# A second order of background items, and the first unit's maxima over 1024 columns, in a two-layer transformer block on one core

## The chip, the core and the metric

The kernel runs on one core of a Trainium2 chip. The metric is device time in microseconds (us), from the launch of the program to its end. A core has five engines with their own in-order instruction queues: TensorE (PE, matmuls; its weight loads are listed as PEld), VectorE (DVE), ScalarE (ACT), GpSimd (POOL) and SyncE (SP, which issues most DMAs here). They meet through semaphores.

## The reference

Activations x are 4 batches of 128 tokens of width 128; a context holds 4 x 2048 tokens. Two layers follow each other, and each has three parts, with a layer norm ahead and a residual around each:

- cross-attention with 16 heads of width 8: softmax(q k^T / sqrt(8)) v over 2048 context tokens, in layer 1 with a mask;
- self-attention over the 128 tokens, with rotary positions and a fixed mask (layer 1: one shared key and value head, causal);
- a mixture of 8 experts with the top two chosen, plus shared experts (GELU in layer 0, gated SiLU in layer 1).

Most of the work is the two cross-attentions: 4 x 16 x 128 x 2048 scores each, with a true maximum taken ahead of each exponential.

## The kernel before

Scores are computed in bf16 from splits of the float32 numbers: three bf16 parts of q and k are stacked along the contraction dimension (96 rows, `qst` and `kst`, the latter lying in `big`), so that one bf16 matmul gives a float32-like product. Stacking k takes DMAs that SP issues (`stack_k`, L1674), six a pair of heads; stacking q takes small matmuls (`xstack`, L706) that ACT or DVE copy into `qst`.

**Units.** A unit (n, half) is 8 heads of one batch of one cross-attention; n runs 0 to 3 in layer 0 and 4 to 7 in layer 1. A unit goes through 16 key tiles (kt). For each, PE computes scores transposed (`score`, L732) into one of two 1024-column PSUM tiles `pS`, ACT takes exp (L1039), and two or three tiles later PE multiplies by the values into `pO` (`pv`, L743). Between the scores PE also computes the *next* unit's scores in the other orientation, 512 columns at a time (`max`, L690), only for DVE to take the row maxima (L1324, in layer 1 L1326). These chunks go through a ring of three one-bank PSUM tiles (`pT`, `pT`, `pX`), which most background work shares. When all 32 chunks are done, DVE combines and negates them (`xmax`, L1331 to L1339), PE turns them (`xshift`, L698), DVE spreads them into spare contraction rows of `qst` (L1346), and the scores of that unit may start.

**The opening.** Unit (0, 0) has nobody ahead to hide its maxima. They stand in the opening, 32 chunks of 512 columns, with small dummy matmuls (`warm`, L646, written to the scores tile) between them. The `xstack` items are mixed in.

**The order.** One list, `PLAN`, holds all steps: `OPENING`, the units of layer 0, `MIDDLE` (experts of layer 0, self-attention of the last batches), the units of layer 1, `ENDING`. Each engine's program walks this list and emits its own part of each item, so the list sets the order of every queue, and only the order among one engine's own items matters. `AFTER` says behind which step of a unit a background item stands. Items that the texts below name: `key`/`split` (a quarter of a batch's keys projected, split on DVE or POOL), `xturn`, `xback`, `xout` (end of a cross-attention), `stats`, `apply`, `turn` (layer norm), `amax`, `aneg`, `ashift`, `attend`, `apv`, `aturn`, `aback`, `aout` (self-attention), `route`, `gt` (router: a chain of some 20 small DVE instructions with one exponential on ACT in it; in layer 0 PE then turns the gates), `mask` (mask bits to a bias, L1314), `up`, `down` (experts).

A ring hands out tiles in the order of claims, so PE waits at a claim until the tile's last reader is done, and everything behind it in PE's queue waits too:

```
def claim(self, key):

    i, k = self.n, len(self.tiles)
    self.n += 1
    self.at[key] = i
    return self.tiles[i % k], self.ready[i % k], (self.free[i % k], i // k)
```

Of the kernel before, what the change touches and what calls it, by code (L numbers as in the profile page):

```python
# [1799 lines left out]
```

## Time and profile before

| | |
|---|---|
| median of 3 runs | 822.3 us (821.35, 822.3, 832.6) |
| the profiled execution's own time | 817.58 us |
| its span, first to last instruction | 815.7 us |
| mean granted TensorE clock | 0.973 of full |
| busy: PE, DVE, ACT, POOL | 93%, 73%, 55%, 13% |
| stages in the span | opening 0 to 49 us, layer 0's units to 298, middle to 433, layer 1's units to 717, ending to 816 |

Busy is the time with an instruction in flight. PE's matmuls are pipelined and their ends are modelled, so 93% is not 93% of PE's peak. The last column of a timeline row, in square brackets, is the idle time of the engine just before the instruction, with what ended it.

### The profile page before, as it was taken

What the parts mean: (1) busy time and instruction counts of PE and PEld (TensorE: products, weight loads), DVE (VectorE), ACT (ScalarE), POOL (GpSimd) and SP (SyncE); (2) the same over time, 40 slices, a digit from 0 to 9 for tenths busy, and PEclk for the clock granted to TensorE, in tenths of its full rate; (3) what the DMA queues carried; (4) which work ended last, traced back from release to release, by engine and by line L of the source; (5) the groups of instructions that cost most, each with busy time, mean ns of one, the idle gap of its engine ahead of it and who ended that gap; (6) DMA issues with size and microseconds to landing.
All of it is one profiled execution on the core that took longest, in us unless ns stands there. A gap on an engine that the chain in (4) does not pass through costs nothing.

```text
span 815.7 us, 20476 instructions
## 1 busy us (share of the span) xinstructions
PE 754.7 (93%) x8219; PEld 481.5 (59%) x8219; DVE 593.3 (73%) x1491; ACT 450.0 (55%) x633; POOL 105.6 (13%) x116
## 2 busy tenths in 40 slices
PE   8889999999999999985998999999999999988788
PEld 4225665655565866672774556556556666655566
DVE  6898889889879555445579977887798786366645
ACT  4326676675575774654543556655645645735332
POOL 3702011011100013305103000300211000010000
PEclk9989999999999999997998999999999999999969
DMA  6742513505442000361005500262064300000000
GB/s 238 152 80 46 95 21 63 95 2 86 72 151 95 2 13 1 58 124 45 1 1 92 117 2 2 52 121 38 2 116 67 115 21 3 2 1 2 1 7 8
DMA packets 17088, 45.05 MB, mean 55 GB/s; under 512 B 6923, under 2 KB 7819, under 8 KB 16139
## 3 DMA queue, kind: packets, MB, share of 16 engines
q1 hardware_dynamic: 14979, 35.59, 21.9%
q0 software_dynamic: 1152, 4.19, 1.9%
q10 hardware_dynamic: 864, 3.96, 1.3%
q8 instruction: 66, 1.08, 0.6%
q14 instruction: 27, 0.22, 0.1%
HBM read 18.30 MB, written 0.26 MB: 23 GB/s over the span
## 4 chain that ended last, share of the span: by engine, by line
PE 73%; DVE 15%; issue 4%; ACT 4%; DMA 1%; POOL 1%; SPq 0%; DVEq 0%; ACTq 0%; POOLq 0%
PE pO L743 13%; PE pS L732 12%; PE pT L690 8%; PE pS L728 6%; PE pX L690 4%; DVE mx L1324 3%; PE pS L859 3%; PE pT L651 3%; PE pT L875 3%; PE pT L678 2%; PE pT L706 2%; PE pT L903 2%; DVE qst L1346 2%; PE pS L892 2%; DVE pT L1326 1%
## 5 line engine op out<-in xcount | busy, mean ns | idle before, releaser
L1039 ACT ACTIVATE p_sb<-pS 128x1024 f32<-128x1024 f32 x136 | 138.1, 1023 | 108.1 <-PE pS L732 105.4
L732 PE MATMUL pS<-qst,big 128*128 128x256 bf16 x1024 | 193.8, 273 | 0.2 <-DVEq L1359 0.2
L732 PEld LDWEIGHTS pS<-qst,big 128*128 128x128 bf16 x1024 | 95.9, 98 | 89.1 <-issue 20.7
L690 PE MATMUL pT<-big,qst 96*128 96x512 bf16 x341 | 132.1, 389 | 7.7 <-DVE mx L1324 3.0
L1326 DVE CUSTOM_DVE_ANT_0 pT<-pT,mbf 128x512 f32<-128x512 f32 x170 | 117.0, 706 | 30.6 <-PE pT L690 28.8
L1324 DVE TENSOR_REDUCE mx<-pT 128x1 f32<-128x512 f32 x171 | 112.7, 684 | 16.3 <-PE pT L690 14.2
L728 PE MATMUL pS<-identb,mbf 128*128 128x512 bf16 x256 | 98.2, 384 | 0.0
L1039 ACT ACTIVATE ctx_sb<-pS 128x1024 f32<-128x1024 f32 x64 | 65.5, 1024 | 46.7 <-PE pS L732 46.6
L1039 ACT ACTIVATE mbf<-pS 128x1024 f32<-128x1024 f32 x64 | 63.9, 1023 | 25.9 <-PE pS L732 25.6
L1326 DVE CUSTOM_DVE_ANT_0 pX<-pX,mbf 128x512 f32<-128x512 f32 x86 | 60.6, 705 | 13.2 <-PE pX L690 12.9
L743 PE MATMUL pO<-p_sb,v_sb 128*9 128x128 f32 x2048 | 68.0, 273 | 0.0
L690 PE MATMUL pX<-big,qst 96*128 96x512 bf16 x171 | 66.4, 389 | 1.0 <-DVE qst L1346 0.4
L1324 DVE TENSOR_REDUCE mx<-pX 128x1 f32<-128x512 f32 x85 | 58.1, 684 | 8.9 <-PE pX L690 8.3
L743 PEld LDWEIGHTS pO<-p_sb,v_sb 128*9 128x9 f32 x2048 | 49.6, 90 | 17.8 <-issue 16.8
L690 PEld LDWEIGHTS pT<-big,qst 96*128 96x128 bf16 x341 | 32.9, 97 | 29.3 <-issue 6.6
L1601 POOL TENSOR_TENSOR kf<-kf,kp 128x512 f32<-128x512 f32 x14 | 16.2, 1155 | 242.3 <-ACT kf L1012 242.1
L859 PE MATMUL pS<-xnt,big 128*128 128x256 f32 x144 | 43.0, 397 | 3.6 <-ACT ctx_sb L1124 1.4
L1135 ACT ACTIVATE ctx_sb<-pS 88x256 f32<-88x256 f32 x40 | 15.1, 379 | 42.1 <-PE pS L892 37.2
L1326 DVE DVE_READ_ACCUMULATOR2_ANT mx<- 128x1 f32 x256 | 35.7, 139 | 0.1
L743 PE MATMUL pO<-ctx_sb,v_sb 128*9 128x128 f32 x1024 | 34.4, 273 | 0.0
L728 PEld LDWEIGHTS pS<-identb,mbf 128*128 128x128 bf16 x256 | 25.3, 99 | 15.3 <-issue 12.4
L743 PE MATMUL pO<-mbf,v_sb 128*9 128x128 f32 x1024 | 34.2, 273 | 0.0
(274 smaller groups left out, 1183.4 us busy)
## 6 DMA issues: line engine op xcount, KB each, us to landing
big<-kp SPq DMA_DIRECT2D x384, 64.0 KB, 2.4
mraw<-in_mask POOLq DMA_DIRECT2D x8, 512.0 KB, 5.4
ctx_sb<-in_ctxt ACTq DMA_DIRECT2D x3, 1024.0 KB, 6.9
big<-in_w1t SPq DMA_DIRECT2D x1, 2304.0 KB
big<-in_w2t SPq DMA_DIRECT2D x1, 2304.0 KB
big<-in_wgu SPq DMA_DIRECT2D x1, 1760.0 KB
ctx_sb<-in_ctxt SPq DMA_DIRECT2D x4, 256.0 KB, 6.1
big<-in_wd SPq DMA_DIRECT2D x1, 880.0 KB
```

The lines of the kernel that those rows point to most:

```text
L651: mm_(tile[:, cols], w, rhs, start=True, stop=True).then_inc(ready, 1)
L678: ins = mm_(tile[:, i * 128:(i + 1) * 128], ctx_sb[:, a:a + 128], wx("wv"), start=True, stop=True)
L690: mm_(tile[:, :], qst[0:SHIFT, b, p, h % 2, :], kst[kst_no(n, half)][0:SHIFT, pair, kc * 512:(kc + 1) * 512], start=True, stop=True).then_ ...
L706: ins = mm_(tile[lo:lo + 32, cols], pick[:, how, p, :, :], parts[:, part, cols], start=(i == 0), stop=(i == len(terms) - 1))
L728: mm_(o, mb[:, n % 2, k], identb[:, None, :].to_broadcast([128, 4, 128]), start=True, stop=False, skip_group_check=True)
L732: ins = mm_(o[:, i * 256:(i + 1) * 256], kst[kst_no(n, half)][:, p, k], qst[:, b, half * PU + p, :, :], start=(layer == 0), stop=True, ski ...
L743: ins = mm_(out[32 * j:32 * j + VW, (g0 + g) * 128:(g0 + g + 1) * 128], vt[:, 4 * (g0 + g) + j, :], p[:, i, (4 * g + j) * 128:(4 * g + j + ...
L859: mm_(tile[:, 0:256], w1_sb[:, ORDER0[i], k * 128:(k + 1) * 128], xnt[:, columns(FG[0][g])], start=True, stop=True)\
L875: ins = mm_(tile[:, j * 128:(j + 1) * 128], hid0[g][i % 2][:, k, j * T:(j + 1) * T], w2_sb[:, ORDER0[i] * C0 + k, :], start=(j == 0 and k ...
L1039: nc.scalar.activation(p[:, i, :], tile[:, :], ACT.Exp).then_inc(free, 1)
L1324: v.tensor_reduce(mx[:, h, kc:kc + 1], tile[:, :], AX.X, ALU.max).then_inc(free, 1)
L1326: v.tensor_tensor_reduce(tile[:, :], tile[:, :], mb[:, n % 2, kc * 512:(kc + 1) * 512], 1.0, -3e38, ALU.add, ALU.max, mx[:, h, kc:kc + 1]) ...
```

## The change

First, the maxima of unit (0, 0). A new item `wide` computes two 512-column products into one two-bank scores tile, and DVE reduces its 1024 columns with one instruction: 16 reductions in place of 32, through the ring of the two `pS` tiles in place of the three one-bank tiles. `xmax` then reduces 16 partial maxima. The `warm` matmuls write to `pO`, and there are 20 single ones in place of 25. Second, background items stand elsewhere in the list; apart from the maxima and the `warm` items the two lists hold the same items. On ACT and DVE nearly all moves pass one to three neighbours; POOL's queue differs in one place (`mload` 2), SP's in none. The diff, cut to the parts that are spoken of:

```
 OPENING = [
...
-    ('xstack', 0, 3), ('max', 0, 0, 0, 0), ('xstack', 0, 4), ('max', 0, 0, 0, 1), ('warm', 1), ('max', 0, 0, 0, 2), ('warm', 1), ('max', 0, 0, 0, 3),
-    ('xstack', 0, 5), ('max', 0, 0, 1, 0), ('warm', 1), ('max', 0, 0, 1, 1), ('warm', 1), ('max', 0, 0, 1, 2), ('xstack', 0, 6), ('max', 0, 0, 1, 3),
...
-    ('warm', 1), ('max', 0, 0, 7, 0), ('warm', 1), ('max', 0, 0, 7, 1), ('max', 0, 0, 7, 2), ('max', 0, 0, 7, 3), ('xmax', 0, 0), ('xshift', 0, 0),
+    ('xstack', 0, 3), ('wide', 0, 0), ('xstack', 0, 4),  ('warm', 1), ('wide', 0, 1), ('warm', 1), 
+    ('xstack', 0, 5), ('wide', 1, 0), ('warm', 1), ('wide', 1, 1), ('xstack', 0, 6), 
+    ('warm', 1), ('wide', 2, 0), ('warm', 1),  ('xstack', 0, 7), ('wide', 2, 1), ('warm', 1), 
+    ('warm', 1), ('wide', 3, 0), ('warm', 1), ('wide', 3, 1), ('warm', 1), 
...
+    ('warm', 1), ('wide', 7, 0), ('warm', 1),  ('wide', 7, 1),  ('xmax', 0, 0), ('xshift', 0, 0),
...
-                tile = pX if n == WARM[0] else pS[0]
+                tile = pX if n == WARM[0] else pO
...
+            def wide(h, j):
+
+                pair = h // 2
+                if j == 0 and h % 2 == 0:
+                    pe.wait_ge(kst_loaded[pair], 16 * NKD)
+                    pe.wait_ge(*tiles.emptied(("xstack", 0, pair)))
+                tile, ready, free = scores.claim(("wide", h, j))
+                pe.wait_ge(*free)
+                for i in range(2):
+                    k = slice((2 * j + i) * 512, (2 * j + i + 1) * 512)
+                    ins = mm_(tile[:, i * 512:(i + 1) * 512], qst[0:SHIFT, 0, pair, h % 2, :], kst[kst_no(0, 0)][0:SHIFT, pair, k],
+                              start=True, stop=True)
+                ins.then_inc(ready, 1)
...
+            def wide(h, j):
+                tile, full, free = scores.full(("wide", h, j))
+                dve.wait_ge(*full)
+                v.tensor_reduce(mx[:, h, j:j + 1], tile[:, :], AX.X, ALU.max).then_inc(free, 1)
+
             def x_max(n, half):
+                first = (n, half) == (0, 0)
                 for i in range(2):
-                    dve.wait_ge(*tiles.emptied(("max", n, half, HU - 1, KC - 2 + i)))
-                do(v.tensor_reduce(mm[:, 0:HU], mx[:, :, :], AX.X, ALU.max))
+                    last = scores.emptied(("wide", HU - 1, i)) if first else tiles.emptied(("max", n, half, HU - 1, KC - 2 + i))
+                    dve.wait_ge(*last)
+                do(v.tensor_reduce(mm[:, 0:HU], mx[:, :, 0:2] if first else mx[:, :, :], AX.X, ALU.max))
```

The order, in the places that are spoken of (`AFTER`, then `MIDDLE`, then `ENDING`):

```
-    ('pv', 0, 0, 3): [('split', 1, 2), ('key', 1, 3)],
-    ('max', 0, 1, 4, 3): [('split', 1, 3)],
+    ('score', 0, 0, 5, 1): [('split', 1, 2), ('key', 1, 3), ('split', 1, 3)],
...
-    ('max', 2, 1, 4, 3): [('xback', 1)],
+    ('max', 2, 1, 5, 0): [('xback', 1)],
...
-    ('pv', 7, 1, 1): [('attend', 1, 1, 0), ('ak', 4), ('swapq', 4)],
+    ('pv', 7, 1, 1): [('aq', 4), ('attend', 1, 1, 0), ('attend', 1, 1, 1), ('ak', 4), ('swapq', 4), ('av', 4)],
...
-    ('score', 7, 1, 12, 1): [('apply', ('f', 1, 0)), ('stq', 4, 3), ('stq', 4, 4)],
-    ('pv', 7, 1, 11): [('turn', ('f', 1, 0)), ('stq', 4, 5)],
-    ('score', 7, 1, 14, 0): [('stq', 4, 6)],
+    ('score', 7, 1, 12, 1): [('stq', 4, 3), ('stq', 4, 4), ('stq', 4, 5)],
+    ('score', 7, 1, 14, 0): [('apply', ('f', 1, 0)), ('turn', ('f', 1, 0)), ('stq', 4, 6)],
     ('score', 7, 1, 14, 1): [('route', 1, 0)],
...
-    ('up0', 0, 1, 3), ('stk', 1, 6), ('swapq', 2), ('up0', 0, 2, 0), ('up0', 0, 2, 1), ('down0', 0, 1, 0), ('down0', 0, 1, 1), ('stk', 1, 7),
-    ('amax', 0, 2, 0), ('amax', 0, 2, 1), ('av', 2), ('swapk', 2), ('up0', 0, 2, 2), ('key', 4, 0), ('amax', 0, 2, 2), ('amax', 0, 2, 3),
+    ('up0', 0, 2, 0), ('up0', 0, 2, 1), ('down0', 0, 1, 0), ('down0', 0, 1, 1), ('up0', 0, 2, 2), ('stk', 1, 7), ('av', 2), ('swapk', 2),
+    ('stq', 2, 0), ('key', 4, 0), ('amax', 0, 2, 0), ('amax', 0, 2, 1), ('amax', 0, 2, 2), ('amax', 0, 2, 3), ('up0', 0, 2, 3), ('up0', 0, 3, 0),
...
-    ('up0', 1, 0, 1), ('up0', 1, 0, 2), ('up0', 1, 0, 3), ('up0', 1, 1, 0), ('turn', ('x', 1)), ('key', 5, 0), ('mask', 0, 1), ('xq', 1),
-    ('key', 5, 1), ('up0', 1, 1, 1), ('xstack', 1, 0), ('fill', 'ones', 0), ('xstack', 1, 1), ('route', 0, 1), ('mload', 2), ('split', 5, 0),
-    ('key', 5, 2), ('split', 5, 1), ('gt', 1), ('key', 5, 3), ('down0', 1, 0, 2), ('split', 5, 2), ('down0', 1, 0, 3), ('xstack', 1, 2),
+    ('turn', ('x', 1)), ('key', 5, 0), ('xq', 1), ('key', 5, 1), ('mask', 0, 1), ('fill', 'ones', 0), ('route', 0, 1), ('split', 5, 0),
+    ('xstack', 1, 0), ('xstack', 1, 1), ('key', 5, 2), ('gt', 1), ('split', 5, 1), ('key', 5, 3), ('mload', 2), ('xstack', 1, 2), ('xstack', 1, 3),
...
-    ('take', 7), ('xturn', 7), ('up1', 0, 0, 0), ('up1', 0, 0, 1), ('stk', 4, 0), ('xback', 7), ('xout', 7), ('amax', 1, 2, 0), ('stats', ('a', 5)),
-    ('up1', 0, 1, 0), ('up1', 0, 1, 1), ('apply', ('a', 5)), ('turn', ('a', 5)), ('down1', 0, 1), ('aq', 5), ('amax', 1, 2, 1), ('up1', 0, 2, 0),
+    ('xturn', 7), ('up1', 0, 0, 0), ('up1', 0, 0, 1), ('xback', 7), ('xout', 7), ('stats', ('a', 5)), ('amax', 1, 2, 0), ('up1', 0, 1, 0),
+    ('up1', 0, 1, 1), ('apply', ('a', 5)), ('amax', 1, 2, 1), ('turn', ('a', 5)), ('down1', 0, 1), ('aq', 5), ('ak', 5), ('up1', 0, 2, 0),
...
-    ('up1', 0, 7, 0), ('up1', 0, 7, 1), ('down1', 0, 6), ('up1', 0, 8, 0), ('ashift', 1, 3), ('up1', 0, 8, 1), ('attend', 1, 3, 0),
-    ('attend', 1, 3, 1), ('down1', 0, 7), ('up1', 0, 9, 0), ('up1', 0, 9, 1), ('apv', 1, 3), ('aturn', 1, 3), ('down1', 0, 8), ('aback', 1, 3),
-    ('down1', 0, 9), ('aout', 1, 3), ('stats', ('f', 1, 1)), ('apply', ('f', 1, 1)), ('turn', ('f', 1, 1)), ('fin', 1, 0), ('up1', 1, 0, 0),
+    ('up1', 0, 7, 1), ('down1', 0, 6), ('ashift', 1, 3), ('up1', 0, 8, 0), ('up1', 0, 8, 1), ('attend', 1, 3, 0), ('attend', 1, 3, 1),
+    ('aout', 1, 2), ('down1', 0, 7), ('up1', 0, 9, 0), ('up1', 0, 9, 1), ('apv', 1, 3), ('aturn', 1, 3), ('aback', 1, 3), ('aout', 1, 3),
+    ('stats', ('f', 1, 1)), ('apply', ('f', 1, 1)), ('down1', 0, 8), ('down1', 0, 9), ('fin', 1, 0), ('turn', ('f', 1, 1)), ('up1', 1, 0, 0),
```

## Rows read from the trace of the kernel before

**Rows 1.** The page, parts 1 and 4: busy time, and the chain that ended last.
```profile
PE 754.7 (93%) x8219; PEld 481.5 (59%) x8219; DVE 593.3 (73%) x1491; ACT 450.0 (55%) x633; POOL 105.6 (13%) x116
...
PE 73%; DVE 15%; issue 4%; ACT 4%; DMA 1%; POOL 1%; SPq 0%; DVEq 0%; ACTq 0%; POOLq 0%
```

**Rows 2.** Windows: PE, PEld, DVE, ACT, POOL busy us, granted PE clock, DMA.
```profile
36.00:38.00 2.00, 2.00 (x7) 0.53 (x6) 2.00 (x5) 0.00 (x0) 0.58 (x1) 1.00 0.73 107
...
50.00:52.00 2.00, 1.43 (x3) 0.31 (x3) 1.85 (x4) 0.00 (x0) 0.00 (x0) 0.50 0.67 127
...
380.00:382.00 2.00, 0.00 (x0) 0.00 (x0) 1.79 (x7) 0.00 (x0) 1.86 (x3) 0.50 0.00 0
...
778.00:780.00 2.00, 2.00 (x8) 1.60 (x8) 0.87 (x4) 1.62 (x3) 0.00 (x0) 0.50 0.00 0
...
788.00:790.00 2.00, 2.00 (x11) 1.84 (x10) 0.23 (x1) 0.00 (x0) 0.00 (x0) 0.50 0.00 0
```

**Rows 3.** Timeline of the opening: start us, length us, instruction, [idle before].
```profile
25.89 0.68 DVE L1324 TENSOR_REDUCE mx<-pT 128x1 f32<-128x512 f32 x1
...
28.39 0.61 PE L706 MATMUL pX<-qp,pick 128*32 128x512 bf16 x4
...
36.18 0.39 PE L690 MATMUL pT<-big,qst 96*128 96x512 bf16 x1
36.50 0.38 PE L646 MATMUL pS<-mhalf 128*8 128x512 bf16 x1
...
47.28 0.68 DVE L1324 TENSOR_REDUCE mx<-pX 128x1 f32<-128x512 f32 x1
...
48.80 0.22 PE L698 MATMUL pT<-identb,mneg 128*32 128x128 bf16 x1 [2.22 <-DVE mneg L1333]
```

**Rows 4.** DVE's groups by line and shape: busy us, mean ns, idle before.
```profile
L1324 DVE TENSOR_REDUCE mx<-pT 128x1 f32<-128x512 f32 x171 | 112.7, 684 | 16.3 <-PE pT L690 14.2 <-DVE qtmp L1273 0.2 <-DVE qf L1275 0.2
...
L1339 DVE TENSOR_REDUCE mm<-mx 128x8 f32<-128x32 f32 x16 | 3.0, 186 | 1.7
```

**Rows 5.** The page, part 5: exponentials on ACT.
```profile
L1039 ACT ACTIVATE p_sb<-pS 128x1024 f32<-128x1024 f32 x136 | 138.1, 1023 | 108.1 <-PE pS L732 105.4
```

**Rows 6.** Timeline of PE: waits in layer 0's units and the middle.
```profile
77.50 0.39 PE L690 MATMUL pT<-big,qst 96*128 96x512 bf16 x1 [0.82 <-DMA big<-kp]
...
182.25 0.33 PE L783 MATMUL pT<-cst,on_t 128*128 128x128 f32 x1 [0.48 <-ACT kf L1012]
...
314.56 0.38 PE L810 MATMUL pT<-keepb,identb 128*128 128x512 bf16 x1 [0.99 <-DVE mbf L1264]
```

**Rows 7.** Timeline of the middle: the second router of layer 0.
```profile
370.09 0.69 DVE L1314 TENSOR_SCALAR mbf<-mraw 128x1024 bf16<-128x1024 int32 x1
...
373.94 0.77 DVE L1231 TENSOR_TENSOR qp<-qf,qp 128x256 bf16<-128x256 f32 x1
...
376.04 0.16 DVE L1426 TENSOR_REDUCE r1c<-pT 128x2 f32<-128x16 f32 x1
...
376.31 1.28 ACT L1104 ACT_TABLE_LOAD   x1
...
377.61 0.22 ACT L1104 ACTIVATE kf<-kf 128x16 f32<-128x16 f32 x1
...
383.60 1.01 PE L849 MATMUL pX<-cst,gates 128*9 128x128 f32 x4 [6.45 <-DVE gates L1455]
```

**Rows 8.** Timeline of the ending: three of PE's waits.
```profile
724.29 0.42 DVE L1500 TENSOR_TENSOR ctx_sb<-ctx_sb,pT 88x256 f32<-88x256 f32 x1 [0.31 <-DVE ctx_sb L1500]
...
725.44 0.30 PE L634 MATMUL pX<-cst,xn 128*128 128x128 f32 x1 [1.47 <-DVE xn L1209]
...
762.24 0.38 PE L826 MATMUL pS<-identb,keepb 128*128 128x512 bf16 x1 [1.11 <-issue]
...
772.10 0.61 DVE L1475 SCALAR_TENSOR_TENSOR mbf<-pX,gates,mbf 128x128 f32<-128x128 f32 x2 [0.59 <-PE pX L903]
...
775.42 0.49 PE L634 MATMUL pT<-cst,xn 128*128 128x128 f32 x2 [3.13 <-DVE xn L1209]
```

More of the change, by code:

```diff
@@ L230 @@
     ('score', 3, 1, 15, 1): [('stq', 1, 7)],
-    ('pv', 3, 1, 14): [('fill', 'ka3', 0)],
-    ('pv', 4, 0, 1): [('fin', 0, 1), ('stats', ('x', 2))],
-    ('pv', 4, 0, 3): [('apply', ('x', 2))],
+    ('pv', 3, 1, 14): [('take', 3), ('stk', 1, 0)],
+    ('max', 4, 1, 0, 1): [('exp table',)],
+    ('max', 4, 1, 3, 1): [('fin', 0, 1)],
+    ('pv', 4, 0, 0): [('stats', ('x', 2))],
+    ('score', 4, 0, 5, 1): [('apply', ('x', 2))],
     ('max', 4, 1, 4, 3): [('mask', 1, 0), ('mload', 3)],
@@ L242 @@
     ('pv', 4, 0, 13): [('xstack', 2, 5)],
-    ('max', 5, 0, 1, 3): [('xstack', 2, 6)],
-    ('pv', 4, 0, 15): [('xstack', 2, 7)],
+    ('pv', 4, 0, 14): [('xstack', 2, 6), ('xstack', 2, 7)],
     ('max', 5, 0, 6, 3): [('val', 5, 0)],
     ('xmax', 5, 0): [('val', 5, 1)],
-    ('xshift', 5, 0): [('val', 5, 2)],
-    ('pv', 4, 1, 13): [('val', 5, 3)],
+    ('max', 5, 1, 0, 3): [('val', 5, 2)],
+    ('max', 5, 1, 1, 1): [('val', 5, 3)],
     ('max', 5, 1, 1, 3): [('key', 6, 0)],
-    ('pv', 4, 1, 15): [('take', 4), ('split', 6, 0), ('key', 6, 1)],
@@ L251 @@
-    ('max', 5, 1, 2, 3): [('split', 6, 1)],
+    ('max', 5, 1, 2, 2): [('take', 4)],
+    ('max', 5, 1, 2, 3): [('split', 6, 0), ('key', 6, 1)],
+    ('score', 5, 0, 3, 0): [('split', 6, 1)],
     ('pv', 5, 0, 1): [('xturn', 4)],
     ('max', 5, 1, 3, 3): [('key', 6, 2)],
-    ('pv', 5, 0, 3): [('split', 6, 2), ('key', 6, 3)],
-    ('max', 5, 1, 4, 3): [('xback', 4), ('split', 6, 3), ('mask', 2, 0), ('mload', 5)],
-    ('pv', 5, 0, 7): [('xout', 4)],
-    ('pv', 5, 0, 9): [('mask', 2, 1), ('mload', 6)],
@@ L258 @@
-    ('max', 6, 0, 6, 3): [('val', 6, 0)],
-    ('xmax', 6, 0): [('val', 6, 1)],
-    ('xshift', 6, 0): [('val', 6, 2)],
-    ('pv', 5, 1, 13): [('val', 6, 3)],
+    ('pv', 5, 0, 2): [('split', 6, 2)],
+    ('pv', 5, 0, 3): [('key', 6, 3)],
+    ('score', 5, 0, 6, 1): [('split', 6, 3)],
+    ('score', 5, 0, 7, 1): [('xback', 4), ('mask', 2, 0)],
+    ('pv', 5, 0, 5): [('mload', 5)],
+    ('max', 5, 1, 6, 3): [('xout', 4)],
+    ('score', 5, 0, 11, 1): [('mask', 2, 1)],
+    ('pv', 5, 0, 9): [('mload', 6)],
@@ L267 @@
     ('pv', 6, 0, 3): [('split', 7, 2), ('key', 7, 3)],
[L268 to L269 removed]
+    ('score', 6, 0, 7, 1): [('xback', 5), ('split', 7, 3), ('mask', 3, 0)],
+    ('score', 6, 0, 9, 0): [('mload', 7)],
     ('score', 6, 0, 9, 1): [('xout', 5)],
[L271 to L273 removed]
+    ('max', 6, 1, 7, 1): [('mask', 3, 1), ('stats', ('a', 3))],
@@ L274 @@
+    ('max', 6, 1, 7, 3): [('mload', 8), ('apply', ('a', 3))],
     ('pv', 6, 0, 13): [('turn', ('a', 3))],
@@ L298 @@
-    ('pv', 7, 0, 11): [('amax', 1, 1, 1), ('apply', ('a', 4))],
-    ('xshift', 7, 1): [('amax', 1, 1, 2), ('attend', 1, 0, 0)],
-    ('pv', 7, 0, 13): [('amax', 1, 1, 3), ('aneg', 1, 1), ('attend', 1, 0, 1), ('turn', ('a', 4))],
-    ('score', 7, 1, 0, 1): [('aq', 4)],
+    ('xmax', 7, 1): [('amax', 1, 1, 0)],
+    ('score', 7, 0, 13, 1): [('ashift', 1, 0), ('amax', 1, 1, 1)],
+    ('pv', 7, 0, 11): [('apply', ('a', 4))],
+    ('score', 7, 0, 14, 1): [('amax', 1, 1, 2), ('attend', 1, 0, 0)],
+    ('pv', 7, 0, 13): [('amax', 1, 1, 3), ('aneg', 1, 1), ('attend', 1, 0, 1)],
```

179 lines of the change are left out of this document (92 added, 87 removed), and 31 rows, old and new, of the table MIDDLE.

## The prediction

> **What bounds the kernel now.** I read the page first. PE is busy 93% of the span and the chain that ended last runs 73% of its length on PE, 15% on DVE [rows 1]. So an item that only moves gains nothing where PE is full; its matmuls are done either way. A gain is a PE wait that goes, or PE time spent at half clock that goes. The windows show where PE is not the limit: in the opening DVE is busy all of 36 to 38 us, around 380 us PE does nothing for two whole microseconds, and at 50, 380, 778 and 788 us the granted clock is 0.50, the lower level of 1.2 GHz [rows 2]. Then I took the timeline of each such place and looked at the bracket ahead of PE's instruction: it names the wait and its length. The sum below is one term per bracket that the new list touches.
>
> **Opening.** The 32 reductions run from 25.89 to 47.28 + 0.68 = 47.96 us, 22.1 us [rows 3]. PE keeps that pace: a 512-column matmul and the next start 0.32 us apart (36.18, 36.50), so a chunk with one dummy takes 0.64 [rows 3]. The trace has no reduction over 1024 columns. Over 512 it takes 0.684 us, over 32 0.186, so a column costs (684 - 186) / 480 = 1.04 ns and 1024 take 0.684 + 0.531 = 1.215 us [rows 4]; 16 of them 19.4 us. Ahead of that DVE waits for PE in the first pairs: between the first six stand four `xstack` of 0.61 us each [rows 3], so four pairs take about 0.64 + 0.61 + 0.32 = 1.57 us, 0.35 over DVE's 1.215, and the one lighter pair between them wins back a part; I take 0.9 us. Together 20.3 in place of 22.1: **-1.8**. Bounds: two halves' price, 16 x 2 x 0.684 = 21.9, is a gain of 0.2 or, with the 0.9, a loss of 0.7; the column rate alone, 16 x 1.06 + 0.9 = 17.9, a gain of 4.2. The slope through two rows of the same instruction is nearest. Rounded out: -4.2 to +0.7. The four `xstack` copies no longer share the maxima's ring, which costs nothing: ACT and DVE do them beside PE. PE's wait ahead of `xshift`, 2.22 us now [rows 3], becomes about 0.5 us longer, since DVE ends with two long reductions, but that lies inside the 16 reductions counted. The shorter combining reduction is below 0.1.
>
> The Trainium skill, page "VectorE: DVE Perf Modes", section on the TRN2 errata, prices a VectorE read from PSUM at 120 cycles plus one for each element at 0.96 GHz. An estimate from it is 0.66 us for 512 columns (the row has 0.684) and 1.19 for 1024, and by the page alone the 16 pairs of reductions would save 2.0 us before PE's part.
>
> **Layer 0's units.** `key` (1, 3) and its split stand one `pv` pair earlier, so SP's stacking DMAs behind them start earlier; the wait of 0.82 us for them [rows 6] goes: **-0.8** (0 to -0.8). `xback` 1 moves one chunk down, and its wait of 0.48 [rows 6] mostly with it: **-0.4** (0 to -0.5). The other moves there pass one or two neighbours while PE is full; I cost them at nothing, covered by PE's own queue.
>
> **Middle.** `amax` (0, 2) followed directly on the last `stk`, whose copy it needs: 0.99 us [rows 6]. Four items now stand between: **-0.9** (0 to -1.0).
>
> `gt` 1 waits 6.45 us for the router's gates [rows 7], the longest wait of PE. Two things move ahead of it. On DVE the router's chain started at 376.04; its new predecessors are the split of q, which ends at 373.94 + 0.77 = 374.71, and the mask of 0.69 [rows 7], which stood ahead of the split before: start 375.40, 0.6 earlier, provided the projection arrives as now. On ACT the exponential's table load ran at 376.31 for 1.28 us, right behind the copy of `xstack` (1, 1), and held the exponential until 377.61 [rows 7]; the new list has that copy behind the router, so ACT is free from the keys' copies on and the load lies ahead of DVE's result: 1.2 earlier. The two add to 1.8; I take **-1.6**, as the chain shares DVE with other work. Bounds: 0 (the split is delayed by as much) to -1.9. Of the 6.45 some 4.8 stay, so PE still falls to half clock there [rows 2].
>
> The Trainium skill, page "ScalarE: Activation LUTs", section "What ACT_TABLE_LOAD costs", adds a drain of 1.38 us to the load's 1.28. By that rule the step would give about 3.2 us. The trace speaks against it here: the activation starts 0.02 us behind the load's end [rows 7].
>
> **Ending.** `turn` of norm (a, 5) waits 1.47 us [rows 8]. The statistics go ahead of a reduction on DVE, but `apply` still stands behind the gated product that ends at 724.71 [rows 8], so only the `amax` put between is won, about 0.6: **-0.6** (-0.3 to -1.4). `attend` (1, 3, 0) waits 1.11 for the shift [rows 8], which now passes one such product of 0.42 and its wait on DVE: **-0.6** (0 to -1.1). The last norm of the attention waits 3.13 [rows 8]. The two `down` that PE had inside that chain move into its wait; but as the chain is one of latencies, the gain is only what DVE did in it for them, the weighing of 0.61 at 772.10 and its link [rows 8]: **-0.7** (0 to -1.2).
>
> **New waits.** Two are plain in the list. In unit (7, 1) both `attend` of batch 1 stand together, so the scores behind them wait for an exponential of 1.02 us [rows 5], half hidden by other matmuls: +0.5. `turn` (f, 1, 0) now stands one score ahead of its router, so that waits for ACT's copy behind an exponential: +0.5. Together **+1.0** (0 to +2.0, both in full). Each removed wait also sends PE into the next one; what comes there isn't in the trace, see the first rival.
>
> **Sum.** -1.8 - 0.8 - 0.4 - 0.9 - 1.6 - 0.6 - 0.6 - 0.7 + 1.0 = -6.4, of which the order gives -4.6. The profiled execution took 817.6 us (span 815.7), so 811.2 on its footing. The median of the runs shown lies 4.7 above it; with the same distance the median becomes **815.9 us**.
>
> **Rivals.**
> 1. *The waits only move.* PE's queue is in order, and a wait taken away there is paid at the next claim of a tile. For it: 15% of the chain is DVE [rows 1]. Against: the brackets of rows 6 to 8 belong to chains that start ahead of the wait and get a head start. Only the opening gains: 815.8, median 820.5.
> 2. *The opening gives nothing*: with two tiles in place of three DVE waits for each pair's second matmul. For it: a pair needs 0.64 us of PE. Against: DVE spends 1.2 on the other tile meanwhile. 813.0, median 817.7.
> 3. *The end keeps its clock.* In the windows at 778 and 788 us PE is full at 1.2 GHz, after waits [rows 2]. With `down` in the wait of 3.13 the clock may stay up, which saves half of what PE spends there at the lower level: 2 us for the two windows, and I take twice that, 4 us, as each stands for a longer stretch. Against: the router's wait behind it stays. 807.2, median 811.9.
> 4. *The opening falls to 1.2 GHz*, the slower side. PE ran at 1.00 there with one dummy to each chunk [rows 2, 3]; now there are 20 for 32 products, and PE waits in longer pieces. Then 52 matmuls take 512 / 1.2 GHz = 0.43 us each, 22.2, and the four `xstack` about 4: PE paces the opening at 26.2, the last reduction ends near 25.9 + 26.2 + 1.2 = 53.3, which is 5.3 later than now. With the order's -4.6 that is 818.3, slower than before by 0.7, median 823.0; it decides where the low clock holds for nearly all of the opening. Against: DVE's pace asks for about the same columns in a microsecond as now.
>
> The Trainium skill, page "TensorE: Matmul & The Clock Gate", "What's actually happening", has the low clock as the default, released by sustained activity; by that rule fewer dummies speak against this change. The trace agrees that the clock falls after PE's waits.
>
> **Numbers.** Chances: forecast 0.50, rival 1 0.18, rival 2 0.10, rival 3 0.14, rival 4 0.05, something else 0.03. The predicted time is the forecast's. Its own terms at their bounds run from about -12 to +3, not all at once; the range of **808 to 823** takes in half of that and all four rivals. 2%, about what a measurement of this kernel tells from no change, is 16 us: no case reaches it, but the runs shown differ by 11 us, so faster by over 2% gets 0.07, slower 0.04, within 0.89.
>
> **What would show it.** In the changed kernel's trace: 16 reductions of about 1.2 us, ending near 46.2 us; clock 1.00 through the opening; no wait of 0.8 for the stacked keys in unit (0, 0); no table load between DVE's first router reduction and the exponential, and `gt` 1 waiting under 5 us; about 0.5 in place of 3.13 ahead of the last `turn`. The forecast is wrong if a reduction takes 1.37 or more, if the units of either layer become longer, or if PE's waits in sum stay what they were.

## The result: 22 to 24 us shorter, where 6.4 were forecast

The changed kernel takes 798.0 us (median of 4 runs, 797.2 to 799.0) against 821.8 for the kernel before, 24 us less. One run of before, at 832.6 us, was in a slower state; the ratio of the means without it is 0.9736, 95% interval [0.9679, 0.9793], which is 21.6 us. The forecast was 815.9 with a range of 808 to 823, so the direction was right and the size was not. The profiled executions stand 817.58 against 797.62 us. The kernel before spreads over 815 to 833 us from run to run, the changed one over 2 us, and the profiled execution of before lies in the lower part of its spread. The traces therefore account for 20 us, the medians for 24.

The page of the changed kernel, parts 1 and 4 (as [rows 1]):

```profile
PE 742.2 (93%) x8214; PEld 477.8 (60%) x8214; DVE 593.5 (75%) x1475; ACT 448.1 (56%) x633; POOL 105.9 (13%) x116
...
PE 78%; DVE 12%; SPq 4%; issue 3%; ACT 2%; DMA 1%; POOL 0%; DVEq 0%; ACTq 0%; POOLq 0%
```

PE's share is 93% as before, in a span 20 us shorter; 12.5 us of its busy time are gone, though the order took no matmul away. The windows of the changed kernel, columns as in [rows 2], at the places that answer to those:

```profile
36.00:38.00 2.00, 1.70 (x8) 0.34 (x7) 2.00 (x3) 0.00 (x0) 0.00 (x0) 1.00 0.71 121
50.00:52.00 2.00, 2.00 (x5) 0.79 (x4) 1.34 (x3) 1.02 (x1) 0.00 (x0) 0.56 0.64 111
370.00:372.00 2.00, 0.00 (x0) 0.00 (x0) 1.79 (x6) 0.00 (x0) 1.37 (x2) 0.50 0.49 193
376.00:378.00 2.00, 2.00 (x14) 1.66 (x14) 0.67 (x2) 1.98 (x4) 1.28 (x2) 0.99 0.00 0
756.00:758.00 2.00, 1.68 (x7) 1.12 (x6) 1.44 (x6) 0.29 (x1) 0.49 (x1) 0.50 0.00 0
768.00:770.00 2.00, 2.00 (x13) 2.00 (x14) 0.00 (x0) 0.00 (x0) 0.00 (x0) 0.64 0.00 0
```

The opening keeps its clock at 1.00 (36 us). The lower level is there after the opening, at the router, at the start of layer 1's units and in the ending, as before; at the router it is over by 376 us.

Where the time went is seen best from stage to stage. Five instructions of PE cut the span: the first turned shift, the first `up0`, the shift of unit (4, 0), the first `up1`, the last matmul. Lengths in us, each from one profiled execution, the median of the runs beside it ("wide only" to "old ending" are experiments told below):

| kernel | opening | units, layer 0 | middle | units, layer 1 | ending | median |
|---|---|---|---|---|---|---|
| before | 48.8 | 250.2 | 132.7 | 286.1 | 94.6 | 821.8 |
| changed | 44.7 | 245.9 | 128.5 | 283.2 | 90.1 | 798.0 |
| changed, run again | 45.1 | 246.8 | 129.2 | 283.6 | 89.9 | 797.6 |
| wide only | 45.1 | 250.0 | 137.5 | 286.7 | 93.3 | 814.7 |
| order only | 48.5 | 245.7 | 128.6 | 283.2 | 89.7 | 800.9 |
| old units, layer 0 | 45.3 | **250.2** | 129.7 | 283.9 | 90.1 | 803.8 |
| old middle | 46.8 | 245.6 | **132.9** | 282.7 | 92.2 | 804.2 |
| old units, layer 1 | 44.3 | 245.7 | 128.4 | **286.4** | 90.1 | 802.3 |
| old ending | 45.2 | 246.8 | 129.2 | 283.6 | **93.5** | 802.5 |
| POOL behind router | 46.0 | 246.6 | **123.0** | 283.1 | 90.1 | 793.2 |

A stage repeats within 0.8 us between the two executions of the changed kernel. A longer stretch at the lower clock can move it further: the ending stands in the new order in the kernel with the old middle too, and takes 92.2 us there, with 17 us at the lower level in place of 10. Each of the five gave 3 to 4.6 us: -4.1, -4.3, -4.1, -2.9, -4.6. The prediction had -1.8, -1.2, -2.5, +1.0 and -1.9.

### The profile page after: what moved, and what is told of

It is laid out like the page before. It is cut to its first block, busy times and chain, and to the rows that moved or that the text cites. A ratio compares the mean times of both kernels' runs of the same rounds, so it can differ in the third digit from the quotient of the medians.

```text
span 795.8 us, 20446 instructions
## 1 busy us (share of the span) xinstructions
PE 742.2 (93%) x8214; PEld 477.8 (60%) x8214; DVE 593.5 (75%) x1475; ACT 448.1 (56%) x633; POOL 105.9 (13%) x116
## 4 chain that ended last, share of the span: by engine, by line
PE 78%; DVE 12%; SPq 4%; issue 3%; ACT 2%; DMA 1%; POOL 0%; DVEq 0%; ACTq 0%; POOLq 0%
PE pO L765 15%; PE pS L754 13%; PE pT L698 8%; PE pS L750 7%; PE pX L698 4%; SPq L1719 4%; PE pS L881 4%; PE pT L897 3%; PE pT L686 2%; PE pT L659 2%; PE pS L914 2%; PE pT L728 2%; DVE mx L1348 1%; PE pT L925 1%; PE pX L686 1%
## 5 line engine op out<-in xcount | busy, mean ns | idle before, releaser
L1063 ACT ACTIVATE p_sb<-pS 128x1024 f32<-128x1024 f32 x136 | 137.5, 1023 | 105.5 <-PE pS L754 104.2
L754 PEld LDWEIGHTS pS<-qst,big 128*128 128x128 bf16 x1024 | 95.6, 98 | 89.7 <-issue 20.6
L1350 DVE CUSTOM_DVE_ANT_0 pT<-pT,mbf 128x512 f32<-128x512 f32 x167 | 115.0, 706 | 26.1 <-PE pT L698 24.4
L698 PE MATMUL pT<-big,qst 96*128 96x512 bf16 x318 | 123.3, 388 | 4.1 <-DVE qst L1377 1.4
L1348 DVE TENSOR_REDUCE mx<-pT 128x1 f32<-128x512 f32 x151 | 99.2, 684 | 13.4 <-PE pT L698 12.3
L1063 ACT ACTIVATE ctx_sb<-pS 128x1024 f32<-128x1024 f32 x64 | 65.3, 1024 | 44.7 <-PE pS L754 44.6
L1350 DVE CUSTOM_DVE_ANT_0 pX<-pX,mbf 128x512 f32<-128x512 f32 x89 | 62.8, 705 | 18.8 <-PE pX L698 18.4
L698 PE MATMUL pX<-big,qst 96*128 96x512 bf16 x162 | 63.0, 389 | 3.0 <-DVE mx L1348 1.9
L1348 DVE TENSOR_REDUCE mx<-pX 128x1 f32<-128x512 f32 x73 | 49.9, 683 | 5.5 <-PE pX L698 4.4
L698 PEld LDWEIGHTS pT<-big,qst 96*128 96x128 bf16 x318 | 30.9, 97 | 18.0 <-DVE mx L1348 3.8
```

Source lines behind the costliest of these rows:

```text
L698: mm_(tile[:, :], qst[0:SHIFT, b, p, h % 2, :], kst[kst_no(n, half)][0:SHIFT, pair, kc * 512:(kc + 1) * 512], start=True, stop=True).then_ ...
L754: ins = mm_(o[:, i * 256:(i + 1) * 256], kst[kst_no(n, half)][:, p, k], qst[:, b, half * PU + p, :, :], start=(layer == 0), stop=True, ski ...
L1063: nc.scalar.activation(p[:, i, :], tile[:, :], ACT.Exp).then_inc(free, 1)
L1348: v.tensor_reduce(mx[:, h, kc:kc + 1], tile[:, :], AX.X, ALU.max).then_inc(free, 1)
L1350: v.tensor_tensor_reduce(tile[:, :], tile[:, :], mb[:, n % 2, kc * 512:(kc + 1) * 512], 1.0, -3e38, ALU.add, ALU.max, mx[:, h, kc:kc + 1]) ...
```

## Experiments

The changed kernel was run once more beside some of them: 797.6 us. Differences below are to 797.8, the mean of its two medians. Each run's mean granted clock is on record, and the time goes with it: the four runs made beside the experiments go from 796.9 us at 0.981 to 799.6 at 0.974. So up to 2.7 us of a difference can go with the clock, and the lengths of stages are the surer reading.

### Which part of the change, which stage of the order

Six kernels take one part each. The order's stages were put together from the two lists, for example for layer 1's units:

```
-AFTER = {**new entries of units 0 to 3, **new entries of units 4 to 7}
+AFTER = {**new entries of units 0 to 3, **old entries of units 4 to 7}
```

> The kernel before with the new opening alone: 16 reductions over 1024 columns, the dummies to pO, the list behind the opening as before. Theory A (the traces of before and after, stage by stage): the 16 reductions take 18.2 us in place of 22.1, so this alone saves 3.9 to 4.1 us, a ratio of 0.995. Rival (the size in the prediction): a reduction over 1024 costs 1.215 us and PE paces the first pairs, 1.8 us saved, ratio 0.998. Second rival: the gain is spent again where the old order puts its first keys, under 1 us.

Wide only: 814.7 us, ratio 0.9951 [0.9917, 0.9986], so 4.0 us, which by its interval could be 1.1 to 6.8; its first shift stands at 45.1 us in place of 48.8, and that decides for the first theory and against the price of the prediction. In this execution the unchanged middle took 137.5 us, 4.8 longer than in the kernel before. Its windows say why:

```profile
392.00:394.00 2.00, 2.00 (x5) 1.38 (x6) 0.00 (x0) 0.68 (x3) 0.00 (x0) 0.50 0.00 0
396.00:398.00 2.00, 2.00 (x14) 1.56 (x13) 1.05 (x3) 0.43 (x2) 0.00 (x0) 1.00 0.00 0
```

PE was back at work from 380 us, full but for a wait of 0.28 at 391.7, but the clock stayed at the lower level until 396; in the trace of before it was back at 387, 3 us behind the wait. The same order can so cost 5 us more or less, and the clock is what differs. The spread of the kernel before goes with it: 36 of its 39 runs beside the experiments go nearly in step from 814.1 us at a mean granted clock of 0.979 to 825.9 at 0.963, and the other three lie beyond, down to 0.947. At which place the clock stays low in them is not shown, as only one execution of it is traced.

> The changed kernel with the old opening: 32 reductions over 512 columns, 25 dummies, everything behind it in the new order. Theory A: the order is worth what the four stages behind the opening lost between the two traces, 4.2 + 3.0 + 4.0 + 4.7 = 15.9 us, ratio 0.981. Rival (the prediction's terms): 4.6 us, ratio 0.994; the rest would be the chip's drift between the two traces.

Order only: 800.9 us, ratio 0.976 [0.971, 0.981]. The order is worth 18.7 us (15.8 to 23.5 by the interval) and the opening 3.1 on top of it. The prediction's 4.6 for the order is refuted.

> The changed kernel with the old order in layer 0's units alone. Theory A (each stage keeps its own gain, as between the two traces): 4.2 us longer than the changed kernel, 802 us, from the waits that the trace of before shows there: stacked keys 0.82, the values behind the shift 0.28 each, DVE's late maxima at 196 and 210 us. Rival (the prediction's terms): 1.2 us longer, 799 us; the rest of the gain came from elsewhere.

803.8 us, 6.0 longer, 4.3 of them in its own stage. The timeline of PE shows old waits back at their places (of the two for DVE's maxima, the 1.09 is no loss of the old order: the second execution of the changed kernel has it too):

```profile
73.98 0.39 PE L696 MATMUL pX<-big,qst 96*128 96x512 bf16 x1 [0.84 <-DMA big<-kp]
...
102.70 1.13 PE L684 MATMUL pT<-ws_x,ctx_sb 128*128 128x128 f32 x8 [0.28 <-DVE mx L1346]
...
192.89 0.39 PE L696 MATMUL pX<-big,qst 96*128 96x512 bf16 x1 [1.09 <-DVE mx L1346]
...
206.38 0.38 PE L696 MATMUL pT<-big,qst 96*128 96x512 bf16 x1 [1.65 <-DVE mx L1346]
```

The row at 102.70 is a projection of values straight behind the shift, which waits for a tile that DVE frees late; there are three such in layer 0. The brackets of this stage add up to 12.9 us here and to 10.0 in the changed kernel, 2.9 of the 4.3. The rest stands in no bracket but in PE's busy time, so no single row carries it.

> The changed kernel with the old middle alone. Theory A: 3.0 us longer than the changed kernel, 801 us; it gains back a shorter wait for the router's gates (6.45 in place of 7.45 us) and loses the waits for the first maxima, for the attention's copies and for ACT at 393 us. Rival (the prediction): 2.5 us longer with the router as the largest part of it; then PE's wait for the gates is longer here than 7.45.

804.2 us, 6.4 longer (799.7 to 805.3), 4.4 in its own stage. The rival fails: the wait for the gates is 6.67 us here, against 7.45 and 6.50 in the two traced executions of the changed kernel, so the router isn't what the old middle loses. These waits are back: 0.40 and 0.42 near 301 us, 0.99 ahead of `amax` (0, 2), 0.84 in place of 0.41 ahead of `turn` (x, 1), and 1.43 for ACT at 386.5.

> The changed kernel with the old order in layer 1's units alone. Theory A: 4.0 us longer than the changed kernel, 802 us, from DVE's late maxima (0.86 at 606 us) and the self-attention's pieces in the last unit. Rival (the prediction): 1.0 us shorter, 797 us, because the two attends of batch 1 stand apart again and the turn of the norm stands two scores ahead of its router.

802.3 us, 4.5 longer, 3.2 in its own stage. The prediction had a loss of 1.0 here from the new order; the old order has the waits instead (timeline of PE in this kernel):

```profile
592.86 0.39 PE L685 MATMUL pT<-big,qst 96*128 96x512 bf16 x1 [0.48 <-DVE mx L1337]
...
665.26 0.39 PE L819 MATMUL pT<-keepb,identb 128*128 128x512 bf16 x1 [0.58 <-DVE qst L1364]
...
671.34 0.49 PE L646 MATMUL pT<-xnt,ws_a 128*128 128x128 f32 x2 [0.34 <-ACTq L1006]
```

The changed kernel has none of these, and none at the two `attend` of batch 1 or at `turn` (f, 1, 0).

> The changed kernel with the old ending alone. Theory A: 4.7 us longer than the changed kernel, 803 us, with the wait of 3.1 us ahead of the last turn back. Rival (the prediction's terms): 1.9 us longer, 800 us, with the clock at the lower level as in the changed kernel. Second rival: the stages are coupled, the four undone parts together make more than 18.7 us, which the whole order was worth beside the kernel before.

802.5 us, 4.7 longer, 3.4 in its own stage. The four undone stages add to 6.0 + 6.4 + 4.5 + 4.7 = 21.6 us, 2.9 more than the order's 18.7, as the second rival has it, but within that figure's interval; in their own stages they add to 15.3. Whether the stages are coupled, or the runs differ by their clock, is open. The ending took 94.6 us in the kernel before and 93.3 and 93.5 in two others with the old order; the difference goes with 3.4 us more at the lower clock, so some 3.3 of the 4.6 are the order's.

### What the opening's gain is made of

The timeline of the opening in the changed kernel, as [rows 3]:

```profile
25.29 18.19 DVE L1363 TENSOR_REDUCE mx<-pS 128x1 f32<-128x1024 f32 x16
...
32.23 0.60 PE L711 MATMUL pS<-big,qst 96*128 96x512 bf16 x2 [0.22 <-DVE mx L1363]
...
44.74 0.22 PE L720 MATMUL pT<-identb,mneg 128*32 128x128 bf16 x1 [2.85 <-DVE mneg L1357]
```

The 16 reductions fill 18.19 us without a gap, 1.13 each from start to start, and now PE waits for DVE (0.22). Two halves in place of the wide reduction:

```
-                v.tensor_reduce(mx[:, h, j:j + 1], tile[:, :], ...)
+                v.tensor_reduce(mx[:, h, 2 * j:2 * j + 1], tile[:, 0:512], ...)
+                v.tensor_reduce(mx[:, h, 2 * j + 1:2 * j + 2], tile[:, 512:1024], ...)
```

> The changed kernel with each 1024-column reduction cut into two of 512 on the same two-bank tile, 32 partial maxima; PE's part and its dummies as in the changed kernel. If the gain of the opening is the wider instruction, DVE needs 32 x 0.64 to 0.68 = 20.5 to 21.9 us in place of 18.2 and the program is 2.3 to 3.7 us longer than the changed one. If it is the larger tiles or the fewer dummies that let PE run ahead, the two stay within 0.7 us of each other.

798.9 us, 1.1 longer than the changed kernel, so nearer to the second case. Its reductions in the timeline of DVE:

```profile
25.14 0.69 DVE L1363 TENSOR_REDUCE mx<-pS 128x1 f32<-128x512 f32 x1 [0.48 <-PE pS L711]
25.75 0.68 DVE L1364 TENSOR_REDUCE mx<-pS 128x1 f32<-128x512 f32 x1
26.34 0.68 DVE L1363 TENSOR_REDUCE mx<-pS 128x1 f32<-128x512 f32 x1
```

Each lasts 0.68 us, yet they start 0.60 apart: a row's length holds about 0.09 that overlaps the next instruction. Fed like this, 32 halves take 19.2 us, and the wider instruction saves only 1.0 of the 3.9. The other 2.9 are PE's: in the old opening DVE was not the limit, though [rows 2] shows it busy all the time. PE had 32 products and 25 dummies at 0.32 us there, 18.2, and the `xstack` between them. In the trace of before the first twelve reductions, with the `xstack` among them, take 9.5 us from start to start where 7.2 would do, and those behind start 0.63 apart where 0.60 would do.

> The changed kernel with the old opening (32 reductions over 512 columns, three one-bank tiles), and without the 25 dummies between them. Theory C: PE paced the old opening, 0.63 us for a product with its dummy; DVE alone needs 0.60 for a reduction (so fed, as in the kernel with two halves). Then 32 reductions take 19.1 to 20 us in place of 22.1, and this kernel is 2 to 3 us shorter than with the dummies (800.9 us) and within 1.5 us of the changed kernel, if the clock stays up. Rival: without dummies PE falls to 1.2 GHz, a product takes 0.43 us, still below DVE's 0.60, so the opening is no longer, but the first unit starts at the lower level and loses 1 to 4 us. Second rival: the reductions' 0.63 is DVE's own pace with one-bank tiles, and nothing is gained.

The edit takes each `('warm', 1)` out of the old opening. 801.5 us, no gain on 800.9. The windows give the reason:

```profile
30.00:32.00 2.00, 1.76 (x6) 0.37 (x7) 1.45 (x3) 0.33 (x2) 2.00 (x1) 0.50 0.59 100
40.00:42.00 2.00, 2.00 (x4) 0.31 (x3) 2.00 (x4) 0.00 (x0) 0.00 (x0) 0.50 0.98 154
```

Without dummies the clock is 0.50 from 24 us to the end of the opening. DVE is full only from 38 us on; ahead of that PE, with the `xstack` at half speed, holds it to between 1.18 and 1.47 of 2.00 up to 36 us. From the thirteenth on, its reductions start 0.60 us apart from the one-bank tiles too, so the second rival fails: 0.63 was not DVE's own pace. The first shift stands at 49.6 us, later than the 48.5 with dummies. So the theory that the dummies were the brake fell: they cost PE time and buy the clock. Whether the larger tiles or the fewer dummies brought the 2.9 us is so not separated.

> The changed kernel without the 20 dummies in the opening. Theory C: DVE sets the pace (1.137 us for a reduction, PE's two products 0.6), so the reductions take the same 18.2 us. The rival of the prediction (the opening falls to 1.2 GHz): then the granted clock in the opening is 0.50, two products take 0.86 us, still under 1.137, and the loss comes only behind the opening: up to 4 us, half of what the first 8 us of the first unit have of PE work. If the clock stays at 1.00 to the last product, the program is within 1 us of the changed kernel.

The same edit in the changed kernel: 798.4 us, 0.6 longer, the first shift at 46.9 in place of 44.7. Windows:

```profile
32.00:34.00 2.00, 0.98 (x4) 0.11 (x2) 2.00 (x3) 1.13 (x2) 2.00 (x1) 1.00 0.60 98
40.00:42.00 2.00, 1.88 (x4) 0.13 (x2) 2.00 (x2) 0.00 (x0) 0.00 (x0) 0.50 0.65 117
```

The clock falls in parts of the opening, but from 30 us on DVE is full at either level: two products start 0.43 us apart at the lower one and still fit under one wide reduction, and the reductions start 1.14 to 1.21 us apart in place of 1.13. The low clock of the fourth rival can be had, but only without the 20 dummies, and then it costs little.

### The router, and POOL beside DVE

The timeline of the changed kernel at its second router, as [rows 7]:

```profile
361.87 1.28 ACT L1128 ACT_TABLE_LOAD   x1
362.89 1.64 DVE L1338 TENSOR_SCALAR mbf<-mraw 128x1024 bf16<-128x1024 int32 x1
364.91 0.21 ACT L1128 ACTIVATE kf<-kf 128x16 f32<-128x16 f32 x1 [1.76 <-DVEq L1464]
366.49 0.17 DVE L1457 TENSOR_REDUCE r1c<-kf 128x2 f32<-128x16 f32 x1
367.95 1.64 DVE L1453 TENSOR_TENSOR kf<-kf,r1c 128x16 f32<-128x16 f32 x1
368.38 1.16 POOL L1634 TENSOR_TENSOR p_sb<-p_sb,kp 128x512 f32<-128x512 f32 x1
372.19 1.01 PE L871 MATMUL pT<-cst,gates 128*9 128x128 f32 x4 [7.45 <-DVE gates L1486]
```

The table load does lie ahead now, as predicted. But the mask takes 1.64 us in place of 0.69, and a 16-element product 1.64; it ends 0.05 us behind POOL's instruction (368.38 + 1.16 = 369.54). Three more of the chain take 0.63 to 0.99 us and end so, while no reduction beside them is longer than 0.17. In the trace of before the chain was hit too, but less: from its first reduction to the gates it takes 7.40 us there, 7.60 here. The edit, on POOL's queue:

```
                 pool.wait_ge(*key_ring(n).emptied(("key", n, kc)))
+                if (n, kc) == (B + 1, 0):
+                    pool.wait_ge(gates_ready, ROUTED["route", 0, 1] + 1)
```

> The changed kernel, with POOL's split of key (5, 0) and all behind it held until the second router of layer 0 has its gates. Theory B: DVE's small router instructions are held by POOL's splits (those that take 0.6 to 1.6 us in place of 0.17 to 0.27 end 0.03 us behind a POOL instruction). Then the router's chain on DVE falls from 7.4 to about 4 us, the mask ahead of it from 1.64 to 0.69, PE's wait for the gates from 7.45 to about 3, and the program is 3 to 6 us shorter than the changed kernel. Rival: the chain is one of latencies between its own links and ACT's exponential; the long instructions move elsewhere, and the program stays within 1 us of the changed kernel. Third: POOL's splits, later by 8 us, hold DVE behind the router as long as they did in it, the gain is under 1.5 us.

793.2 us (792.4 to 794.1), 4.6 shorter than the changed kernel and the shortest of all; ratio to before 0.967 [0.961, 0.972]. Its timeline:

```profile
363.58 0.69 DVE L1338 TENSOR_SCALAR mbf<-mraw 128x1024 bf16<-128x1024 int32 x1
...
367.97 0.18 DVE L1453 TENSOR_TENSOR kf<-kf,r1c 128x16 f32<-128x16 f32 x1
...
368.86 0.37 PE L871 MATMUL pT<-cst,gates 128*9 128x128 f32 x1 [3.42 <-DVE gates L1486]
368.88 1.15 POOL L1636 TENSOR_TENSOR p_sb<-p_sb,kp 128x512 f32<-128x512 f32 x1 [9.24 <-DVE gates L1486]
```

The mask is back at 0.69, the products at 0.18, the wait at 3.42, the chain at 4.52; nothing is paid behind it. The Trainium skill, page "SBUF — State Buffer", section "Who interferes with whom", has the rule: DVE and GpSimd share a port pair, and while a GpSimd instruction that reads SBUF holds it, a DVE instruction with two SBUF inputs or in a 2-port mode is blocked, but a reduction never contends. The trace agrees on both, with 1.64 against 0.18 and 0.17.

> The kernel before, with POOL's split of key (5, 0) and all behind it held until the second router of layer 0 has its gates. Theory B: DVE's router is free of POOL here too; PE's wait for the gates falls from 6.45 to about 4 us (the table load stays in it), and as PE is idle for less time there, the stretch at the lower clock, which held 10 us in one traced execution of the old middle and 24 in another, is short: 3 to 8 us less than the kernel before. Rival: what the old middle loses is its order on PE and ACT; under 1.5 us.

The same edit in the kernel before: 816.4 us, ratio 0.9948 [0.9912, 0.9984], 4.5 us beside the runs of before on that chip (820.9). The wait falls from 6.45 to 4.50 us, and in the traced execution the clock was low from 379 to 393 us, though PE worked again from 379.9. The spread remains, 812 to 821, so POOL is not its cause.

### Single pieces

> The changed kernel with the 27 projections of values at their old places, three of them in layer 0 straight behind the shift. Theory A: each of those waits 0.28 us again for a tile that DVE frees late, 0.8 to 1.5 us in all, so a fifth to a third of what layer 0's units gave. Rival: one wait moves into the next, no difference beyond 0.4 us; then the gain of the units isn't made of single moves.

Only the entries of `val` go back to their old places. 800.9 us, 3.1 longer; three waits of 0.26 to 0.28 behind the shift are back, 0.8 us in all. The traced execution itself is only 0.3 to 2.2 us longer than the two of the changed kernel, and its layer 0 stage takes 247.2 us against 245.9 and 246.8. At a mean clock of 0.974 two of its runs took 800.8 and 800.9, the changed kernel 799.6. So some 1.2 of the 3.1 us stand at the same clock, and where they all lie is open.

> The changed kernel with the two last down of group 0 back inside the chain of the last attention (behind aturn and aback, ahead of aout), all else as in the changed kernel. The prediction's step: the chain from the turned output to the norm's turn is 0.7 us longer (5.9 us in the changed kernel, 6.5 in the one before), and nothing else: 0.7 us. Rival: the wait of 3.1 us ahead of the turn comes back in full and with it the longer stretch at the lower clock: 2 to 4 us.

```
-    ('aback', 1, 3), ('aout', 1, 3), ... ('down1', 0, 8), ('down1', 0, 9), ('fin', 1, 0), ('turn', ('f', 1, 1)),
+    ('down1', 0, 8), ('aback', 1, 3), ('down1', 0, 9), ('aout', 1, 3), ... ('turn', ('f', 1, 1)), ('fin', 1, 0),
```

800.4 us. In its trace the chain from `aturn` to the norm's turn is 6.54 us in place of 5.87, as predicted, and the ending is 0.3 to 0.5 us longer. The wait ahead of the turn is back in full, but not the longer stretch at the lower clock:

```profile
760.03 0.50 PE L642 MATMUL pX<-cst,xn 128*128 128x128 f32 x2 [3.13 <-DVE xn L1233]
```

The median says 2.6, which is the rival's size. At a clock of 0.974 its runs took 800.4 and 801.2, the changed kernel 799.6, so 0.8 to 1.6 remain at the same clock; the trace has no more than the 0.7.

> The changed kernel with the old order between the output of self-attention (1, 2) and the attends of (1, 3): the output's addition ahead of the last maxima, the shift one up later. The prediction's step: 0.6 us, from the wait ahead of the first attend. Rival: DVE reaches the four maxima later by the addition and its wait, and the shift, attend and everything behind it by 1 to 2 us.

```
-    ('up1', 0, 6, 1), ('down1', 0, 5), ... ('ashift', 1, 3), ('up1', 0, 8, 0), ... ('aout', 1, 2), ('down1', 0, 7),
+    ('up1', 0, 6, 1), ('aout', 1, 2), ('down1', 0, 5), ... ('up1', 0, 8, 0), ('ashift', 1, 3), ... ('down1', 0, 7),
```

801.6 us (796.8 to 802.6), 3.8 longer, 2.8 of them in the ending. DVE's spreading of the shift in this kernel, and PE's wait behind it:

```profile
744.28 2.38 DVE L1377 TENSOR_TENSOR qst<-pT,cst 32x1024 bf16<-32x1024 bf16 x2 [0.24 <-DVE ctx_sb L1531]
...
745.61 0.38 PE L848 MATMUL pS<-identb,keepb 128*128 128x512 bf16 x1 [1.31 <-issue]
```

and in the changed kernel:

```profile
742.94 2.38 DVE L1377 TENSOR_TENSOR qst<-pT,cst 32x1024 bf16<-32x1024 bf16 x2
...
744.27 0.38 PE L848 MATMUL pS<-identb,keepb 128*128 128x512 bf16 x1 [0.46 <-issue]
```

Two small instructions ahead of it on DVE and their waits put the whole self-attention back by 1.2 us from the stage's start. Up to the norm's turn it is 1.6. The other 1.2 lies behind the turn, where the clock is low for longer; the kernel with the old middle has a like stretch and a like ending without this edit, so it can't be put down to the move.

> The changed kernel with POOL behind the router, and key (3, 2) and split (3, 1) at their old, earlier places. In the trace of the changed kernel PE waits 0.96 us for the stacked keys of batch 3, which the kernel before did not; the step for batch 1 took a like wait away. If the later key is the cause, that wait is gone, and the program is up to 1 us shorter than with POOL behind the router alone (793.2 us). Rival: PE waits as long for DVE's maxima behind it, no difference.

794.1 us (790.1 to 796.3): no difference from 793.2. The waits in the changed kernel, in its second execution, and then here:

```profile
186.05 0.39 PE L698 MATMUL pT<-big,qst 96*128 96x512 bf16 x1 [0.96 <-DMA big<-kp]
...
189.84 0.39 PE L698 MATMUL pX<-big,qst 96*128 96x512 bf16 x1 [0.50 <-DVE mx L1348]
```

```profile
186.58 0.39 PE L698 MATMUL pT<-big,qst 96*128 96x512 bf16 x1 [0.34 <-DMA big<-kp]
...
190.98 0.39 PE L698 MATMUL pX<-big,qst 96*128 96x512 bf16 x1 [1.09 <-DVE mx L1348]
```

```profile
186.04 0.39 PE L697 MATMUL pT<-big,qst 96*128 96x512 bf16 x1 [0.46 <-DMA big<-kp]
...
190.33 0.39 PE L697 MATMUL pX<-big,qst 96*128 96x512 bf16 x1 [1.01 <-DVE mx L1347]
```

What the keys take less, DVE takes more, but from one execution to the next and without an edit. The kernel with POOL behind the router alone has 0.36 and 1.09, so the earlier key did not shorten the wait, and the expectation that it would be gone fails.

## Why the prediction missed, step by step

**Opening, -1.8 against -3.9.** The mechanism was right for 1.0 us of it, the wider instruction. The other 2.9 are PE's spacing of the old opening, for which the sum had no gain but a loss of 0.9 in the first pairs, which did not come. The prediction saw PE keep a pace of 0.64 for a chunk, and still compared the two openings by the lengths of DVE's rows. The length came out as it said (1.215 us); what was mis-sized is the pace: fed, a half costs 0.598 and a wide one 1.13. The prediction's estimate from the Trainium skill, page "VectorE: DVE Perf Modes", section on the TRN2 errata, was 1.19 us for 1024 columns; the trace's 1.13 from start to start is below it, its row's 1.215 above.

**Layer 0's units, -1.2 against -4.3.** The waits for keys and `xback` 1 went, though a wait for the keys of batch 3 came, 0.96 in one execution and 0.34 in the other. What failed is the sentence that the other moves pass neighbours while PE is full and cost nothing. They are the larger part: DVE's late maxima (1.66 us before, 1.13 now), the values behind the shift (three of 0.27 to 0.28), and 1.5 us that no bracket shows, as PE is busy for 239.75 us of the stage before and for 238.20 now. A busy share of 93% did not mean that PE was never held.

**Middle, -2.5 against -4.1.** `amax` (0, 2) came as said. `gt` 1 missed: 1.6 less was forecast, and the wait is 7.45 us in one execution and 6.50 in the other, 1.0 and 0.05 more. The table load went as predicted (DVE waits 0.34 us for the exponential in place of 1.45), and POOL's splits took it back, 4.52 us of chain without them against 7.60. The middle gained all the same, from waits that the sum had not priced: 0.40 and 0.41 at 308 us of the kernel before, others below 0.5, and this one:

```profile
392.83 1.13 PE L859 MATMUL pS<-xnt,big 128*128 128x256 f32 x4 [1.43 <-ACT ctx_sb L1124]
```

**Layer 1's units, +1.0 against -2.9.** Both new waits failed to appear. Waits of 0.86 at 606 us and of 0.3 to 0.6 in the last unit went, which no term had.

**Ending, -1.9 against -4.6.** The last norm's chain is 0.67 shorter; 0.7 was said. `turn` of (a, 5) gained nothing against the kernel before: its wait fell from 1.47 to 0.83, as the term said, but the one ahead of it is 1.51 in place of 0.87.

```profile
705.95 0.46 PE L811 MATMUL pX<-ws_x,on 128*128 128x128 f32 x2 [1.51 <-DVE on L1433]
...
710.12 0.30 PE L642 MATMUL pT<-cst,xn 128*128 128x128 f32 x1 [0.83 <-DVE xn L1233]
```

Its place is 7.7 us behind the stage's start in both. The kernel with the old ending has 1.51 and 1.47 and the turn at 7.9, so the ending's own order won 0.2. `attend` (1, 3) and what hangs on it was worth 1.6 up to the norm's turn, not 0.6. Self-attention (1, 2), for which the sum had no term, has its turn 1.8 earlier (30.8 us behind the stage's start in the kernel with the old ending, 28.9 in the two with one piece undone). Half of that lies between the first `attend` and the turn (8.4 and 7.5 us), where the two `attend` now stand side by side; the other half lies ahead of them. The same move in unit (7, 1) had been priced as a loss.

**Rivals.** That waits only move holds for single places, not for the sum. These are windows over the four stages behind the opening, in the kernel before and then in the changed one:

```profile
sum 763.60, PE 714.37 PEld 466.62 DVE 554.45 ACT 433.41 POOL 84.92; mean PE 178.59 PEld 116.65 DVE 138.61 ACT 108.35 POOL 21.23
```

```profile
sum 747.76, PE 707.75 PEld 466.07 DVE 555.98 ACT 431.76 POOL 85.58; mean PE 176.94 PEld 116.52 DVE 139.00 ACT 107.94 POOL 21.40
```

PE's idle time fell from 49.2 to 40.0 us, twice the 4.6 forecast for the order. The other 6.6 of the 15.8 us are PE's busy time with the same matmuls, and a sum over waits could not hold them; part is clock, as the lower level lasts 37.5 us behind the opening before and 30.7 now, and the rest is open. That the opening gives nothing, or falls to 1.2 GHz, is refuted by the wide-only kernel and the clock of 1.00. The clock at the end: the part behind the norm's turn is 38.8 us against 40.3, with less time at the lower level. The kernel with the old ending has the shorter part as well, so the order did not cause it.

**The range** was too narrow above all because it was built from the waits with brackets, and every unlisted move was given a zero with no bounds.
